# Gated cross-attention and ternary feed-forward: w2 rounded by GpSimd without a minimum, part of w1 rounded before it is turned, new orders

## The edit

GpSimd's rounding of w2 ends with a second multiplication, by 1.0, in place of a minimum (the sign or the maximum and multiplication when the bank is emptied stay as they were). The last four row blocks of w1 are rounded by GpSimd into the room of w3's half floats, turned as half floats in pairs, and clipped when VectorE empties the bank; the third clip of w1 is gone. The score store is issued by ScalarE. The lists of all five engines are reordered.

```diff
+    ROWS = [(t, t + 1) for t in range(7)] + [(7, 9), (9, 11)]
+    RAW = 7
+    CLIPS = [(0, 4), (4, RAW)]
-    ROWS_ACT = [0, 4, 5, 8, 9]
-    ROWS_DVE = [1, 2, 3, 6, 7, 10]
+    ROWS_ACT = [0, 4, 5]
+    ROWS_DVE = [1, 2, 3, 6, 7, 8]
...
+            def conv_rows(u):
+                lo, hi = ROWS[u]
+                pool.wait_ge(w_scaled, 1)
+                g.tensor_scalar(w1q[:, lo - RAW:hi - RAW, :], raw[0][:, lo:hi, :], w_scale[:, 0:1], 1.0, ALU.mult,
+                                ALU.mult).then_inc(w1_q, 1)
             def conv_w(w, n):
...
-                    g.tensor_scalar(w2q[:, lo:hi, :], raw[w][:, lo:hi, :], w_scale[:, w:w + 1], TINY, ALU.mult,
-                                    ALU.min).then_inc(w_q_pool, 1)
+                    g.tensor_scalar(w2q[:, lo:hi, :], raw[w][:, lo:hi, :], w_scale[:, w:w + 1], 1.0, ALU.mult,
+                                    ALU.mult).then_inc(w_q_pool, 1)
...
             affine_x(0)
             slopes_x(1)
+            quant_x(0)
+            affine_x(1)
+            conv_rows(7)
             step_x(0)
-            affine_x(1)
-            quant_x(0)
+            conv_rows(8)
+            slopes_x(2)
             conv_w(1, 2)
             conv_w(1, 3)
-            dequant_gate(0)
-            quant_x(1)
             conv_w(1, 4)
-            slopes_x(2)
             affine_x(2)
             affine_x(3)
+            quant_x(1)
+            dequant_gate(0)
             step_x(1)
...
+            def store_sj(n):
+                act.wait_ge(scores_sb, n + 1)
+                act.dma_start(sj_rows[n].rearrange("(p t) -> p t", p=P),
+                              s_half[:, n, 1, :]).then_inc(sj_stored[n - PRODUCTS], 16)
...
             conv_w(1, 1)
-            score(4)
+            sum_w(2, 0)
+            sum_w(2, 1)
             evac_w(1, 1)
             evac_w(1, 2)
...
             make_x(1)
+            stats_x(2)
             scale_w(1)
...
+                if u < RAW:
+                    v.tensor_scalar(w1T[:, :, lo * P:hi * P], ps_rows[u % 6].rearrange("p (k c) -> p k c", k=KD),
+                                    w_scale[:, 0:1], TINY, ALU.mult, ALU.min).then_inc(rows_dve, 1)
+                else:
+                    v.tensor_scalar(w1T[:, :, lo * P:hi * P], ps_rows[u % 6].bitcast(F16).rearrange("p (k c) -> p k c", k=KD),
+                                    TINY, -TINY, ALU.min, ALU.max).then_inc(rows_dve, 1)
...
-            turn_x(2)
             load_x(10)
             load_x(11)
-            load_x(12)
-            store_sj(2)
-            turn_x(3)
+            turn_x(2)
+            turn_x(3)
+            turn_x(4)
+            turn_w3(0)
+            load_x(12)
...
             up_product(6)
+            last_product(0)
             gate_product(7)
-            last_product(0)
             last_product(1)
```

More of the change, by code:

```diff
@@ L242, in flamingo_gated_ffn @@
         w_q_act = sem("w_q_act")
+        w1_q = sem("w1_q")
         rows_ps = sem("rows_ps")
@@ L391, in _ @@
             load_x(9)
-            turn_x(2)
             load_x(10)
             load_x(11)
+            turn_x(2)
+            turn_x(3)
+            turn_x(4)
+            turn_w3(0)
             load_x(12)
-            store_sj(2)
-            turn_x(3)
             load_x(13)
+            turn_x(5)
             load_x(14)
-            turn_x(4)
-            turn_x(5)
+            load_x(15)
             spread_sj(2)
-            load_x(15)
-            turn_w3(0)
+            turn_h(0)
             turn_x(6)
-            turn_h(0)
             turn_w3(1)
+            load_ctx(3)
             turn_w3(2)
-            load_ctx(3)
-            turn_x(7)
             turn_w3(3)
             turn_h(1)
-            store_sj(3)
+            turn_x(7)
             turn_h(2)
+            spread_sj(3)
+            turn_x(8)
             turn_h(3)
-            spread_sj(3)
+            turn_h(4)
+            turn_h(5)
+            turn_x(9)
             store(0)
[L418 to L422, removed]
             turn_x(10)
@@ L425, in _ @@
             turn_h(6)
+            store(1)
             store(2)
+            turn_x(12)
+            turn_h(7)
             store(3)
-            turn_h(7)
+            turn_h(8)
+            turn_h(9)
             store(4)
-            turn_x(12)
+            store(5)
             turn_x(13)
-            turn_h(8)
-            store(5)
-            turn_h(9)
             turn_x(14)
+            turn_x(15)
             store(6)
+            turn_h(10)
             store(7)
-            turn_x(15)
-            turn_h(10)
             turn_h(11)
             turn_h(12)
+            turn_h(13)
             store(8)
-            turn_h(13)
             store(9)
@@ L450, in _ @@
             store(13)
+            store(14)
             store_half(0)
-            store(14)
             store_half(1)
@@ L606, in _ @@
             slopes_x(1)
+            quant_x(0)
+            affine_x(1)
+            conv_rows(7)
             step_x(0)
-            affine_x(1)
-            quant_x(0)
+            conv_rows(8)
+            slopes_x(2)
             conv_w(1, 2)
             conv_w(1, 3)
-            dequant_gate(0)
-            quant_x(1)
             conv_w(1, 4)
-            slopes_x(2)
             affine_x(2)
             affine_x(3)
+            quant_x(1)
+            dequant_gate(0)
             step_x(1)
+            dequant_up(0)
+            dequant_x(1)
+            ctx_product(2)
             hidden_floors()
-            dequant_x(1)
-            dequant_up(0)
+            quant_x(2)
             slopes_x(3)
-            quant_x(2)
-            ctx_product(2)
+            step_x(2)
             quant_x(3)
-            step_x(2)
-            dequant_x(2)
             conv_w(2, 0)
             conv_w(2, 1)
+            dequant_x(2)
             quant_x(4)
+            quant_x(5)
+            step_x(3)
+            quant_h(0)
+            dequant_x(3)
             conv_w(2, 2)
[L632 to L635, removed]
+            quant_h(1)
             quant_x(6)
-            quant_h(1)
+            quant_x(7)
+            conv_w(2, 3)
             dequant_h(0)
             step_x(4)
[L640 to L643, removed]
             slopes_x(4)
             ctx_product(3)
-            quant_h(3)
             mean_x(0)
             affine_x(8)
+            dequant_x(4)
+            mean_x(1)
+            quant_h(2)
             affine_x(9)
-            add_x(0)
             dequant_h(1)
             quant_x(8)
[L653 to L656, removed]
+            quant_h(3)
+            add_x(0)
             quant_h(4)
             quant_h(5)
+            quant_x(9)
+            step_x(5)
+            dequant_x(5)
             dequant_h(2)
-            dequant_x(5)
-            quant_h(6)
+            add_x(1)
             slopes_x(5)
-            mean_x(2)
             quant_x(10)
@@ L666, in _ @@
             quant_x(11)
-            affine_x(14)
-            quant_h(7)
             step_x(6)
             dequant_x(6)
+            quant_h(6)
+            dequant_h(3)
             add_x(4)
-            affine_x(15)
-            mean_x(3)
[L674 to L682, removed]
+            quant_h(7)
+            quant_x(12)
+            add_x(5)
+            affine_x(14)
+            quant_h(8)
+            quant_h(9)
+            dequant_h(4)
+            affine_x(15)
+            add_x(6)
+            step_x(7)
+            quant_x(13)
+            quant_x(14)
+            mean_x(2)
+            quant_x(15)
+            add_x(8)
+            dequant_x(7)
+            quant_h(10)
+            mean_x(3)
+            add_x(9)
             step_x(8)
             dequant_h(5)
[L685 to L689, removed]
+            dequant_x(8)
             quant_h(11)
+            dequant_h(6)
+            quant_h(12)
             add_mean(14)
-            dequant_x(8)
-            add_x(9)
-            quant_h(12)
             quant_h(13)
+            dequant_h(7)
             quant_h(14)
-            dequant_h(6)
-            dequant_h(7)
             add_x(10)
@@ L836, in _ @@
             score(1)
-            score(2)
-            score(3)
             sum_w(0, 2)
             sum_w(0, 3)
+            score(2)
             square_x(0)
-            ctx_out(1)
+            score(3)
             evac_rows(0)
             evac_rows(4)
+            ctx_out(1)
             evac_rows(5)
             sum_w(1, 0)
+            evac_x(0)
             sum_w(1, 1)
-            evac_x(0)
             sum_w(1, 2)
             scores_out(1)
-            evac_rows(8)
-            evac_rows(9)
             conv_w(1, 1)
-            score(4)
+            sum_w(2, 0)
+            sum_w(2, 1)
             evac_w(1, 1)
             evac_w(1, 2)
-            evac_x(1)
-            square_x(1)
             evac_w(1, 3)
             evac_w(1, 4)
-            sum_w(2, 0)
+            square_x(1)
+            score(4)
+            silu(0)
+            evac_x(1)
+            sum_w(2, 2)
```

(226 more changed lines are left out.)

19 lines of the change are left out of this document (5 added, 14 removed).

## What the kernel has to compute

```python
def _weight_quant(w):
    scale = 1.0 / jnp.clip(jnp.mean(jnp.abs(w)), EPS)
    return jnp.clip(jnp.round(w * scale), -1, 1) / scale
def _bitlinear(x, w):
    xn = _rmsnorm(x)
    xq = _ste(xn, _act_quant(xn))
    wq = _ste(w, _weight_quant(w))
    return jnp.einsum('bsd,hd->bsh', xq, wq)
...
    si = einsum('bnd,d->bn', ctx, Wi[0]); sj = einsum('bnd,d->bn', ctx, Wj[0])
    xattn = 0.6 * sigmoid(si[:, :, None] + sj[:, None, :] + b[0]) + 0.4 * layernorm(x)
    x = x + tanh(g_xattn[0]) * xattn
    z = layernorm(x)
    gate = silu(_bitlinear(z, w1)); up = _bitlinear(z, w2)      # w1, w2: 1408 x 512
    x = x + tanh(g_ffn[0]) * _bitlinear(gate * up, w3)          # w3: 512 x 1408
```

## Where the time went without the edit

| | before |
|---|---|
| median of 3 runs | 164.44 us (164.4 to 165.51) |
| the profiled execution | 164.02 us, span 162.2 us, mean granted TensorE clock 0.943 |
| busy TensorE / VectorE / ScalarE / GpSimd | 85% / 72% / 65% / 68% of the span |
| GpSimd, w2's rounding (L560) | 3 instructions, 11.7 us, mean 3909 ns |
| TensorE, turning w2 (L1361) | 9.9 us idle before it, 8.1 of them for GpSimd's L560 |
| SyncE's queue, score store (L324) | waited 3.5 us for VectorE, 2 times |

### One profiled run, no edit

One profiled execution on the slowest core, in us unless ns is written; L12 is line 12 of the kernel. 1 busy time (PEld: TensorE's weight loads), 2 busy tenths in 40 slices (PEclk: granted clock), 3 DMA queues, 4 the chain that ended last, 5 costly groups with the idle time before them and its releaser, 6 DMA issues.

```text
span 162.2 us, 2386 instructions
## 1 busy us (share of the span) xinstructions
PE 137.5 (85%) x711; PEld 75.2 (46%) x711; DVE 116.9 (72%) x180; ACT 105.7 (65%) x174; POOL 110.8 (68%) x156
## 2 busy tenths in 40 slices
PE   1797763235999799996999999999999999999990
PEld 1686763123454344442444454444444544444470
DVE  0239998910989998989895999999339960668532
ACT  3189989334899955999739855829687264372240
POOL 3222607997896896994989976899893598578040
PEclk9999699555999999999999999999999999999998
DMA  4999999930006931999869292199165019869673
GB/s 131 300 409 406 409 423 419 383 135 0 0 11 207 113 96 49 231 172 211 162 93 226 45 206 51 32 118 290 34 121 144 13 34 165 178 147 232 144 221 133
DMA packets 46005, 27.96 MB, mean 172 GB/s; under 512 B 37543, under 2 KB 37928, under 8 KB 45992
## 3 DMA queue, kind: packets, MB, share of 16 engines
q1 hardware_dynamic: 45984, 27.80, 65.5%
q10 hardware_dynamic: 8, 0.00, 0.0%
HBM read 14.55 MB, written 4.20 MB: 116 GB/s over the span
## 4 chain that ended last, share of the span: by engine, by line
PE 55%; POOL 15%; DMA 8%; DVE 7%; issue 6%; SPq 6%; DVEq 0%; ACT 0%; POOLq 0%; ACTq 0%
PE ps L1378 30%; PE ps L1415 22%; POOL hqT L560 7%; DMA xqT<-xq 5%; SPq L335 3%; DMA c_all<-in_x_dram 3%; PE ps L1410 1%; POOL ln_r L491 1%; POOL hqT L574 1%; DVE w_abs L1042 1%; POOL c_all L506 1%; POOL xq L545 1%; PE ps L1294 1%; DVE raw L1108 1%; SPq L341 1%
## 5 line engine op out<-in xcount | busy, mean ns | idle before, releaser
L1378 PE MATMUL ps<-w1T,xqT 128*128 128x512 f16 (+1 forms) x192 | 41.4, 366 | 2.9 <-DMA xqT<-xq 2.9
L1378 PE MATMUL ps<-w2T,xqT 128*128 128x512 f16 (+1 forms) x192 | 40.7, 361 | 0.0
L1108 DVE SCALAR_TENSOR_TENSOR raw<-ps,deq,raw_room 128x1408 f32<-128x1408 f32 x16 | 26.9, 1683 | 17.8 <-PE ps L1378 10.6
L1415 PE MATMUL ps<-w3T,hqT 128*128 128x512 f16 x165 | 37.2, 379 | 0.0
L794 ACT ACTIVATE raw_room<-ps,deq 128x1408 f32<-128x1408 f32 x16 | 22.9, 1430 | 21.1 <-PE ps L1378 15.6
L1378 PEld LDWEIGHTS ps<-w1T,xqT 128*128 128x128 f16 x192 | 18.8, 99 | 23.5 <-issue 5.2
L1378 PEld LDWEIGHTS ps<-w2T,xqT 128*128 128x128 f16 x192 | 18.6, 98 | 20.2 <-DVE raw L1108 0.7
L1115 DVE TENSOR_REDUCE h_top<-raw 128x1 f32<-128x1409 f32 x16 | 25.7, 1607 | 0.1
L1415 PEld LDWEIGHTS ps<-w3T,hqT 128*128 128x128 f16 x165 | 16.1, 98 | 18.4
L584 POOL TENSOR_SCALAR hq<-raw,h_scale 128x1408 f16<-128x1408 f32 x15 | 22.6, 1506 | 2.1 <-DVE h_scale L1118 1.9
L805 ACT ACTIVATE junk<-raw 128x1410 f16<-128x1410 f32 x16 | 21.9, 1371 | 2.3 <-DVE raw L1108 2.3
(11 more groups left out here) (102 smaller groups left out, 185.9 us busy)
## 6 DMA issues: line engine op xcount, KB each, us to landing
c_all<-in_x_dram SPq DMA_DIRECT2D x16, 256.0 KB, 10.0
out_dram<-out_ring SPq DMA_DIRECT2D x15, 256.0 KB, 3.1
raw<-in_L_ffn_w_dram SPq DMA_DIRECT2D x4, 704.0 KB, 12.3
raw_room<-in_L_ffn_w_dram SPq DMA_DIRECT2D x3, 768.0 KB, 8.3
raw<-in_L_ffn_w_dram SPq DMA_DIRECT2D x3, 768.0 KB, 11.9
hq<-in_ctx_dram SPq DMA_DIRECT2D x2, 256.0 KB, 6.5
raw_room<-in_L_ffn_w_dram SPq DMA_DIRECT2D x1, 512.0 KB, 10.4
raw<-in_L_ffn_w_dram SPq DMA_DIRECT2D x1, 512.0 KB, 11.4
```

Of the source, the lines that this page charges most:

```text
L1108: v.scalar_tensor_tensor(out=hid[:, t % HS, 0:H], in0=ps_up[:, 0:H], scalar=deq[:, 1, t:t + 1], in1=gate[:, t % GATES, :], op0=ALU.mult, o ...
L1378: last = m.matmul(bank[:, lo:hi], xqT[:, i % XT, k, :], wT[w][:, k, lo:hi], start=(k == 0), stop=(k == KD - 1))
L1415: last = m.matmul(ps_y[t % 2], hqT[:, t % HT, k, :], w3T[:, :, k, :], start=(k == 0), stop=(k == KH - 1))
```

## On the chip

New time over old: 0.9725, so faster.

The changed kernel takes 160.11 us (median of 4 runs, 159.78 to 160.36) beside 164.42 us of the kernel before on the same chip: ratio 0.9725, 95% interval 0.9677 to 0.9773. The forecast was 156.8 us, so the direction holds, and the gain is 4.3 us where 7.6 us were forecast. Ratios and their intervals go by undisturbed executions alone, and of one experiment (two factors and a hidden product issued early) the profile is of a disturbed one, so its rows are not read.

What follows compares the result with a forecast made beforehand. The end was taken to follow from when TensorE's first product starts, held by GpSimd's w2 rounding, and whether the dense run stays dense. 164.4 - 6.7 (start) - 2.9 (x-tile stops) + 2.0 (VectorE) = 156.8 us, range 153.5 to 160.8.

Steps and rivals of the forecast that it cites:

- The main cause: GpSimd's w2 rounding: three roundings without the minimum take 3.2 us in place of 11.7, 8.5 us less on GpSimd.
- The start of the products: TensorE's first product, which waits for w2, starts at 33 us instead of 39.7: 6.7 us gained.
- The stops for transposed x tiles: TensorE's two stops go, as the score store leaves SyncE's queue and x tiles are rounded earlier: up to 2.9 us.
- what the dense run gives back: VectorE's idle time is used up, so each pause of it delays a TensorE product: 2 us taken off the gain.
- The other side: Tighter orders make VectorE and transposes late for five or six products, about 2 us each: 166 us; slower by over 1%, 0.04.

## Review

### Why the forecast had the direction and too large a gain

**The main cause: right.** The forecast put the gain on GpSimd's w2 rounding without the minimum. With that edit alone the old kernel took 160.37 us, beside 160.11 us for the whole change and about 164.4 us before; with the minimum put back into the changed kernel it took 167.15 us. So the main cause of the faster time is the one operation: three roundings of 1024 columns fell from 11.7 to 3.6 us, and the first product started at 33.3 us in place of 39.7. No gain of the rest of the change is shown beside it: with the minimum in place it is about 2% slower than the kernel before.

**The start of the products: right.** 33 us was forecast, by pricing the new rounding from w3's rounding of the same form (1.44 us for 1408 columns, hence 1.05 us for 1024); 1.1 to 1.4 us and 33.30 us were measured. That the roundings save 8.1 us and the start moves by only 6.4 us was foreseen from steps put ahead of them: in the changed kernel w2's scale stood at 27.2 us and the roundings began at 28.91 us, with GpSimd's slopes between. With the minimum alone removed, none of those steps is there, and the first product still started at 33.35 us. That trace does not speak against them: its roundings began at 27.49 us, in the one of before at 25.45 us, as w2's scale came 2 us later, behind a ScalarE sum that stood behind TensorE, which had a granted clock of 0.50 from 20 to 24 us in place of 0.90 (the loads were alike, 421 and 424 GB/s). The start has some spread of its own: in three traces of kernels that differ from the changed one only in steps behind the start, it was 32.12 to 32.82 us.

**The stops for transposed x tiles: right on their going, wrong on their worth.** The forecast let them vanish, 2.9 us; 0.57 us was left. With the minimum alone removed 3.3 us of such waits stay, so it is the rest of the change that removes them; which part, the store or the orders, was not separated. That their going is worth as much again in time did not hold, as the next step shows.

**The step that failed: what the dense run gives back.** The forecast took off 2 us, for VectorE alone, so that with the 2.9 us the run from the first product to TensorE's end should have become 0.9 us shorter. It became 3.39 us longer (118.77 to 122.16 us): 3.1 us of waiting for VectorE and 1.8 us for ScalarE appeared, 4.9 us where 2 were allowed. About 1.4 us more of the lengthening stand in no listed wait, and the first product took 0.8 us less at its higher clock, which the sum did not hold either.

Most of this is not the price of the early start. With the minimum alone removed the products started as early, and the run took 119.84 us, 2.3 us less than in the whole change; with the minimum put back, the new orders had a run of 122.8 us from the same start as the kernel before, which needs 118.8 (about 1.2 us of the difference comes from gate products at a lower clock). So in both pairs the rest of the change lengthens the run: beside the minimum alone it takes 2.7 us of stops for x tiles away and brings 3.9 us of waits for VectorE and ScalarE. The time of the run with the minimum alone came out no better because 5.31 us followed TensorE's end, where the whole change has 2.94 us; 1.5 us of that is the longer issue of its last store, whose cause is open. Which of the new orders costs the most was not tried.

Three runs on the changed kernel show how such waits hang together. With GpSimd's factors for silu issued earlier, their waits went and two others came (1.39 and 1.04 us, the first behind a score that waited 2.55 us for a DMA): 159.94 us, no change. With about 9 us of VectorE's work taken away, its first wait fell from 1.42 to 0.32 us and the next wait for silu rose from 0.33 to 1.50 us: 158.86 us. With both, and a silu moved ahead of the score, the time was 156.17 us, the run 119.03 us, and the waits in it 3.0 us in place of 5.6. So waits on VectorE, on GpSimd's factors and on the score path stand behind each other, and in the first two runs taking one away uncovered another. The last run leaves out three quarters of the columns of eight maxima, so it is no version of the kernel; it shows where time is. Whether the moved factors and the moved silu would do without taking work from VectorE was not run.

**The tail: not foreseen.** From TensorE's end to the end of the span it went from 3.72 to 2.94 us, 0.78 us of gain that the sum did not hold. In the trace of before the last two output steps waited 1.15 us for a GpSimd step that adds the mean; in the changed kernel this step was done at 150.96 us, 4.5 us ahead of TensorE's end. It covers a part of the miss in the step above.

```profile
158.24 0.88 DVE L1147 SCALAR_TENSOR_TENSOR out_ring<-ps,h_deq,c_all 128x256 f32<-128x256 f32 x2 [1.15 <-POOL c_all L553]
```

```profile
150.26 0.70 POOL L550 TENSOR_SCALAR c_all<-c_all,x_mean 128x512 f32<-128x512 f32 x1
```

**The other side:** that late tiles would eat the whole gain (166 us) did not come. Some of it did: six products waited for VectorE or ScalarE, at 0.3 to 1.45 us each and not about 2, and the longer run took back about half of the 6.4 us.

### What to carry to other kernels

Price a two-operation instruction by its own form: a row of the same engine, type and pair of operations stood in the profile (w3's rounding), and gave the size of the gain before anything was built. When a first long wait goes, list what each engine must do behind it, and look for the waits that stood just behind; here removing one of them alone brought 0 to 1.3 us, and several together 3.9 us. To find such a row of waits, take several away at once, and then ask which were needed. When a change joins one edit with new orders, run the edit alone and compare the span piece by piece: two equal times here hid a run of products that the new orders made 2.3 us longer.

### What the runs showed of the hardware that was not expected

GpSimd's scalar instruction over 1024 columns from 32-bit to 16-bit floats takes 3.7 us with a multiplication and a minimum, and 1.12 us with two multiplications: 3.6 and 1.1 ns a column. VectorE did the same multiplication and minimum over the same shape in 0.76 us. The Trainium skill, GPSIMD Engine Reference, section 4.1 Engine selection, holds that on GpSimd elementwise work with one input runs roughly at line rate; the trace roughly agrees for the two multiplications (1.12 us, beside the 0.76 us of VectorE) and not for the form with the minimum, where the measurement decides.

A tiny GpSimd step can be held by VectorE. In the changed kernel the factors of two tiles, 128x4, which elsewhere take 0.20 us, took 1.17 us, and they end as VectorE's addition of two SBUF tensors ends (46.98 + 1.43 = 48.41 us). Another small step, 128x2, took 1.21 us in the same way under the next such addition, where its like take 0.20 us. GpSimd's timeline and VectorE's timeline of the changed kernel:

```profile
47.31 1.17 POOL L533 TENSOR_TENSOR deq<-x_step,w_deq 128x4 f32<-128x4 f32 x1
...
53.02 1.21 POOL L513 TENSOR_TENSOR x_step<-x_top,rnorm 128x2 f32<-128x2 f32 x1
...
55.61 0.20 POOL L533 TENSOR_TENSOR deq<-x_step,w_deq 128x4 f32<-128x4 f32 x1
```

```profile
46.98 1.43 DVE L1034 SCALAR_TENSOR_TENSOR c_all<-th_ring,t,c_all 128x1024 f32<-128x1024 f32 x1
...
52.89 1.28 DVE L1034 SCALAR_TENSOR_TENSOR c_all<-th_ring,t,c_all 128x1024 f32<-128x1024 f32 x1 [0.72 <-ACT c_all L760]
```

The silu that waits for the factors then started at 48.51 us. The Trainium skill, SBUF — State Buffer, section SBUF: two separate sides, says that VectorE and GpSimd share a port pair as an exclusive lock, which a VectorE instruction with two SBUF inputs holds for its whole length against a GpSimd instruction that reads SBUF. The trace agrees: 1.17 us beside 0.20. What this lock costs the kernel in all was not tried.
